# An LSTM step with the forget gate in a bank of its own, the cell by one scan per half, and o read in two pieces

## What was changed

The forget gates of both halves and both blocks in flight get one bank (`f_ps`), `ig_ps` keeps i and g, and o of half 1 lies in slot 2 of the `ig_ps` bank of half 0. In a step, the matmuls of f come first, then i and g of half 0, of half 1, then o by halves. ScalarE takes the sigmoid of f and o itself. VectorE multiplies f with the old cell (`kept`) and makes the new cell of a half by one scan over 32 elements, four slots per sequence, where before there were two operations. The bank of f is cleared by four memsets in each of 14 blocks, since it is never opened by a start flag after the warm-up.

```diff
+        f_ps = pb("f_ps", [P, 2 * KC, BT, N])
+        def o_at(q, h):
+            return o_ps[q][:, 0] if h == 0 else ig_ps[q][0][:, 2]
+        def slot(scan, i):
+            return scan[..., i:SLOTS * N:SLOTS]
...
# ScalarE, step(n, s)
+                act.wait_ge(f_summed, t)
+                nc.scalar.activation(forget[r][:], f_ps[:, KC * q:KC * q + KC, s, :], ACT.Sigmoid,
+                                     scale=unscale_reg).then_inc(forget_ready, 1)
                 for h in HALVES:
-                    act.wait_ge(gates_ready[h], t)
-                    nc.scalar.activation(tg[r][h][:, 0:3, :], ifg_ps[q][h][:, 0:3, s, :], ACT.Tanh,
-                                         scale=unscale_reg).then_inc(tg_ready[h], 1)
-                act.wait_ge(o_summed, t)
-                nc.scalar.activation(to[r][:], o_ps[q][:, 0:KC, s, :], ACT.Tanh, scale=unscale_reg)
+                    act.wait_ge(ig_summed[h], t)
+                    nc.scalar.activation(slot(scan_in[r][:, h], 2), ig_ps[q][h][:, 0:2, s, :], ACT.Tanh,
+                                         scale=unscale_reg).then_inc(ig_ready[h], 1)
                 for h in HALVES:
+                    act.wait_ge(o_summed[h], t)
+                    ins = nc.scalar.activation(so[r][:, h], o_at(q, h)[:, s, :], ACT.Sigmoid, scale=unscale_reg)
...
                     act.wait_ge(c_ready[h], t + 1)
-                    nc.scalar.activation(tc[r][h][:], tg[1 - r][h][:, 3, :], ACT.Tanh,
+                    nc.scalar.activation(tc[r][h][:], slot(cells[1 - r][:, h], 3), ACT.Tanh,
                                          scale=0.5).then_inc(tc_ready[h], 1)
...
# VectorE
+            def kept(t):
...
+                nc.vector.tensor_tensor(slot(scan_in[r][:, :, 0], 3), forget[r][:], slot(cells[r][:], 3),
+                                        ALU.mult).then_inc(kept_ready, 1)
             def cell(t, h):
-                nc.vector.scalar_tensor_tensor(out=uv[r][h][:], in0=tg[r][h][:, 0:2, :], scalar=1.0,
-                                               in1=tg[r][h][:, 2:4, :], op0=ALU.add,
-                                               op1=ALU.mult).then_inc(uv_ready[h], 1)
-                dve.wait_ge(uv_ready[h], t + 1)
-                nc.vector.scalar_tensor_tensor(out=tg[1 - r][h][:, 3, :], in0=uv[r][h][:, 1, :], scalar=0.5,
-                                               in1=uv[r][h][:, 0, :], op0=ALU.mult,
-                                               op1=ALU.add).then_inc(c_ready[h], 1)
+                dve.wait_ge(ig_ready[h], t + 1)
+                dve.wait_ge(kept_ready, t + 1)
+                nc.vector.tensor_tensor_scan(cells[1 - r][:, h], scan_in[r][:, h, 0], scan_in[r][:, h, 1], 0.0,
+                                             ALU.add, ALU.mult).then_inc(c_ready[h], 1)
...
             def step(n, s):
+                kept(t)
+                if 0 < n < NB - 1 and s < 4:
+                    zero_forget(n + 1, s)      # memset of a quarter of the dead half of f_ps
...
# TensorE, recurrence(n, q, s)
                 pe.wait_ge(hi_made[0], t)
-                hi_products(0, 0)
-                pe.wait_ge(tg_ready[1], t)
-                hi_products(0, 1)
-                pe.wait_ge(hi_made[1], t)
-                hi_products(1, 0)
-                pe.wait_ge(lo_made[0], t)
-                products(0, 0, H_lo, wh_hi)
-                products(0, 1, H_lo, wh_hi, [0])
-                pe.wait_ge(lo_made[1], t)
-                products(1, 0, H_lo, wh_hi).then_inc(gates_ready[0], 1)
-                products(0, 1, H_lo, wh_hi, [1, 2])
-                hi_products(1, 1)
-                products(1, 1, H_lo, wh_hi).then_inc(gates_ready[1], 1)
+                for h in HALVES:
+                    hi(F, h, 0)
+                    low_weight(F, h, 0)
+                pe.wait_ge(o1_read, t)
+                for gate in (G, I):
+                    hi(gate, 0, 0)
+                for gate in (G, I):
+                    low_weight(gate, 0, 0)
+                pe.wait_ge(ig_ready[1], t)
+                for gate in (G, I):
+                    hi(gate, 1, 0)
+                pe.wait_ge(hi_made[1], t)
+                for h in HALVES:
+                    hi(F, h, 1)
+                    low_weight(F, h, 1)
+                hi(G, 0, 1)
+                pe.wait_ge(lo_made[0], t)
+                for h in HALVES:
+                    lo(F, h, 0)
+                pe.wait_ge(lo_made[1], t)
+                lo(F, 0, 1)
+                lo(F, 1, 1).then_inc(f_summed, 1)
+                # i, g of half 0: the 7 matmuls left, then ig_summed[0]; of half 1: 10, then ig_summed[1]
...
+                for h in HALVES:
+                    if h == 1:
+                        pe.wait_ge(ig_ready[0], t + 1)
+                    for k in range(KC):
+                        hi(O, h, k)
+                        low_weight(O, h, k)
+                        ins = lo(O, h, k)
+                    ins.then_inc(o_summed[h], 1)
```

More of the change, by code:

```diff
@@ L116, in lstm_modulated_residual @@
         o_sb = sb("o_sb", [P, 2, D])
-        tg = [[sb(f"tg{q}{h}", [P, 4, N]) for h in HALVES] for q in range(2)]
-        to = [sb(f"to{q}", [P, KC, N]) for q in range(2)]
-        uv = [[sb(f"uv{q}{h}", [P, 2, N]) for h in HALVES] for q in range(2)]
+        SLOTS = 4
+        scan_in = [sb(f"scan_in{q}", [P, KC, 2, SLOTS * N]) for q in range(2)]
+        cells = [sb(f"cells{q}", [P, KC, SLOTS * N]) for q in range(2)]
+        forget = [sb(f"forget{q}", [P, KC, N]) for q in range(2)]
+        so = [sb(f"so{q}", [P, KC, N]) for q in range(2)]
         tc = [[sb(f"tc{q}{h}", [P, N]) for h in HALVES] for q in range(2)]
@@ L126, in lstm_modulated_residual @@
         H_lo = [sb(f"H_lo{h}", [P, WIN, WIN, N], F16) for h in HALVES]
[L130 to L138, removed]
+        ig_ps = [[pb(f"ig_ps{q}{h}", [P, 4, BT, N]) for h in HALVES] for q in range(2)]
+        f_ps = pb("f_ps", [P, 2 * KC, BT, N])
+        o_ps = [pb(f"o_ps{q}", [P, 4, BT, N]) for q in range(2)]
+        side_ps = pb("side_ps", [P, 512])
+        y_ps = side_ps[:, 0:D]
+        xT_ps = side_ps[:, D:D + KC * P]
+        r_ps = side_ps[:, D:D + KC * P]
+        free_ps = ig_ps[1][1][:].rearrange("p a t s -> p (a t s)")
+        condT_ps = free_ps[:, 0:KC * N].rearrange("p (k s) -> p k s", k=KC)
+        max_row_ps = free_ps[0:1, P:2 * P]
+        max_all_ps = free_ps[:, 2 * P:2 * P + 1]
         x_loaded = [sem(f"x_loaded{q}") for q in range(2)]
@@ L166, in lstm_modulated_residual @@
         h0_ready = sem("h0_ready")
-        first_summed = [sem(f"first_summed{h}") for h in HALVES]
+        first_f_summed = sem("first_f_summed")
+        first_ig_summed = [sem(f"first_ig_summed{h}") for h in HALVES]
         first_o_summed = sem("first_o_summed")
-        rescaled = [sem(f"rescaled{h}") for h in HALVES]
+        f_rescaled = sem("f_rescaled")
+        ig_rescaled = [sem(f"ig_rescaled{h}") for h in HALVES]
         o_rescaled = sem("o_rescaled")
-        wx_doubled = [sem(f"wx_doubled{k}") for k in range(KC)]
+        wx_halved = [sem(f"wx_halved{k}") for k in range(KC)]
         bias_ready = sem("bias_ready")
@@ L186, in lstm_modulated_residual @@
         pool_prep = sem("pool_prep")
[L188 to L191, removed]
+        f_summed = sem("f_summed")
+        ig_summed = [sem(f"ig_summed{h}") for h in HALVES]
+        o_summed = [sem(f"o_summed{h}") for h in HALVES]
+        forget_ready = sem("forget_ready")
+        ig_ready = [sem(f"ig_ready{h}") for h in HALVES]
+        kept_ready = sem("kept_ready")
+        f_zeroed = sem("f_zeroed")
+        o1_read = sem("o1_read")
         c_ready = [sem(f"c_ready{h}") for h in HALVES]
@@ L320, in _ @@
             nc.scalar.reg_load(unscale_reg, unscale[0:1, 0:1].bitcast(I32))
+            act.wait_ge(first_f_summed, 1)
+            nc.scalar.activation(forget[0][:], f_ps[:, 0:KC, 0, :], ACT.Sigmoid).then_inc(forget_ready, 1)
+            rescale(f_ps[:, 0:KC]).then_inc(f_rescaled, 1)
+            act.wait_ge(scan_set, 2 * 4)
             for h in HALVES:
-                act.wait_ge(first_summed[h], 1)
-                nc.scalar.activation(tg[0][h][:, 0:3, :], ifg_ps[0][h][:, 0:3, 0, :], ACT.Tanh).then_inc(tg_ready[h], 1)
-                rescale(ifg_ps[0][h], 3, rescaled[h])
+                act.wait_ge(first_ig_summed[h], 1)
+                nc.scalar.activation(slot(scan_in[0][:, h], 2), ig_ps[0][h][:, 0:2, 0, :], ACT.Tanh).then_inc(ig_ready[h], 1)
+                rescale(ig_ps[0][h][:, 0:2]).then_inc(ig_rescaled[h], 1)
                 if h == 0:
@@ L347, in _ @@
             for h in HALVES:
-                nc.vector.memset(tg[0][h][:, 3, :], 0.0).then_inc(c0_ready, 1)
+                nc.vector.memset(cells[0][:, h], 0.0).then_inc(c0_ready, 1)
                 for part in (H_hi, H_lo):
                     nc.vector.memset(part[h][:].rearrange("p w t s -> p (w t s)").bitcast(I32), 0).then_inc(c0_ready, 1)
+            for q in range(2):
```

(152 more changed lines are left out.)

89 lines of the change are left out of this document (47 added, 42 removed).

## The computation

```python
def step(carry, xw_t):                 # 256 steps, N = 8 sequences, H = D = 256
    prev_h, prev_c = carry
    a = xw_t + prev_h @ Wh             # xw = x @ Wx + b, all steps at once
    i = sigmoid(a[:, :H]);  f = sigmoid(a[:, H:2*H])
    o = sigmoid(a[:, 2*H:3*H]);  g = tanh(a[:, 3*H:])
    next_c = f * prev_c + i * g
    next_h = o * tanh(next_c)
    return (next_h, next_c), next_h
x = x + lstm(x, cond, Wx, Wh, b)
ys = cond / 16                         # second layer: a modulated product
d = rsqrt((ys * ys) @ (weight * weight) + 1e-8)
x = x + ((x * ys[:, None, :]) @ weight) * d[:, None, :]
```

## Baseline

| what | value |
|---|---|
| time, median of three runs (lowest to highest) | 520.34 us (520.3 to 521.94) |
| the profiled execution: its own time, its span | 519.28 us, 517.5 us |
| TensorE matmuls busy | 470.6 us, 91% of the span, 13,145 instructions |
| VectorE busy | 369.0 us, 71%, 2,734 instructions |
| ScalarE busy | 241.1 us, 47%, 1,354 instructions |
| chain that ended last, by engine | PE 60%, DVE 27%, ACT 7%, issue 5% |
| VectorE operation on 128x8 (c into `tg`), on 128x128 (Z) | 167 ns, 284 ns each |
| mean granted TensorE clock | 0.998 |

### Its profile

How to read it: one execution, slowest core, us unless ns; L and a number is a source line. 1 busy time by engine, 2 the same in 40 slices (tenths; PEclk the granted TensorE clock), 3 DMA queues, 4 the chain that set the end, 5 groups by cost and what they waited for, 6 DMA issues and landing times.

```text
span 517.5 us, 30580 instructions
## 1 busy us (share of the span) xinstructions
PE 470.6 (91%) x13145; PEld 413.0 (80%) x13145; DVE 369.0 (71%) x2734; ACT 241.1 (47%) x1354; POOL 7.4 (1%) x19
## 2 busy tenths in 40 slices
PE   8889999989999899999989999899999989999885
PEld 6878878878788788878878788788878878788774
DVE  6687677776777777677776777777677776777775
ACT  3545454454444545454454544545454454544442
POOL 5000000000000000000000000000000000000000
PEclk9999999999999999999999999999999999999999
DMA  6000000000000000000000000000000000000000
GB/s 214 14 4 4 3 25 4 3 25 4 23 4 24 4 4 25 3 25 3 4 25 4 23 5 23 4 4 25 3 24 5 3 24 4 13 4 14 3 4 23
DMA packets 5656, 8.53 MB, mean 16 GB/s; under 512 B 624, under 2 KB 5008, under 8 KB 5520
## 3 DMA queue, kind: packets, MB, share of 16 engines
q1 hardware_dynamic: 5360, 6.44, 4.1%
q10 hardware_dynamic: 160, 0.14, 0.1%
HBM read 4.48 MB, written 2.10 MB: 13 GB/s over the span
## 4 chain that ended last, share of the span: by engine, by line
PE 60%; DVE 27%; ACT 7%; issue 5%; DVEq 0%
PE ifg_ps L722 44%; DVE tg L410 11%; DVE uv L406 9%; ACT tg L291 7%; DVE H_hi L418 6%; PE o_ps L722 5%; PE ifg_ps L642 4%; PE y_ps L658 2%; PE o_ps L642 2%; PE turn_ps L623 1%; PE o_ps L779 1%; PE turn_ps L662 1%; DVE chunk_max L365 0%; PE ifg_ps L652 0%; PE ifg_ps L772 0%
## 5 line engine op out<-in xcount | busy, mean ns | idle before, releaser
L722 PE MATMUL ifg_ps<-H_hi,wh_hi 128*128 128x32 f16 x3060 | 195.5, 177 | 41.2 <-DVE H_hi L418 38.3
L722 PEld LDWEIGHTS ifg_ps<-H_hi,wh_hi 128*128 128x128 f16 x3060 | 147.2, 96 | 94.4 <-DVE H_hi L418 93.5
L291 ACT ACTIVATE tg<-ifg_ps 128x24 f32<-128x24 f32 x510 | 97.4, 191 | 217.1 <-PE ifg_ps L722 195.6
L722 PE MATMUL ifg_ps<-H_hi,wh_lo 128*128 128x32 f16 x3060 | 191.9, 176 | 0.0
L406 DVE SCALAR_TENSOR_TENSOR uv<-tg 128x16 f32<-128x16 f32 x512 | 87.9, 172 | 113.2 <-ACT tg L291 112.3
L722 PE MATMUL ifg_ps<-H_lo,wh_hi 128*128 128x32 f16 x3060 | 153.5, 176 | 0.0
L722 PEld LDWEIGHTS ifg_ps<-H_hi,wh_lo 128*128 128x128 f16 x3060 | 148.5, 96 | 0.0
L722 PEld LDWEIGHTS ifg_ps<-H_lo,wh_hi 128*128 128x128 f16 x3060 | 112.7, 96 | 0.0
L297 ACT ACTIVATE tc<-tg 128x8 f32<-128x8 f32 x510 | 104.2, 204 | 16.3
L410 DVE SCALAR_TENSOR_TENSOR tg<-uv 128x8 f32<-128x8 f32 x512 | 85.3, 167 | 17.5
L418 DVE SCALAR_TENSOR_TENSOR H_hi<-to,tc 128x8 f16<-128x8 f32 x510 | 85.3, 167 | 8.8 <-ACT tc L332 0.8
(11 more groups left out here) (108 smaller groups left out, 261.2 us busy)
## 6 DMA issues: line engine op xcount, KB each, us to landing
out_dram<-o_sb SPq DMA_DIRECT2D x16, 128.0 KB, 2.3
x_in<-in_x_dram SPq DMA_DIRECT2D x15, 128.0 KB, 2.6
wh_sb<-in_L_cond_Wh_dram SPq DMA_DIRECT2D x2, 512.0 KB, 4.6
wx_sb<-in_L_cond_Wx_dram SPq DMA_DIRECT2D x2, 512.0 KB, 6.8
w_sb<-in_L_cond_weight_dram SPq DMA_DIRECT2D x1, 256.0 KB, 7.2
x_in<-in_x_dram ACTq DMA_DIRECT2D x1, 128.0 KB, 5.5
bias_rows<-in_L_cond_b_dram SPq DMA_DIRECT2D x3, 4.0 KB
cond_sb<-in_cond_dram ACTq DMA_DIRECT2D x1, 8.0 KB
```

Of the source, the lines that this page charges most:

```text
L291: nc.scalar.activation(tg[r][h][:, 0:3, :], ifg_ps[q][h][:, 0:3, s, :], ACT.Tanh, scale=unscale_reg).then_inc(tg_ready[h], 1)
L722: ins = nc.tensor.matmul(to[:, window, :], w[:, k, cols], part[k][:, s % WIN], start=False, stop=True, skip_group_check=True)
```

## Forecast, written ahead of the run

The prediction took one serial recurrence of 256 steps, about 1.94 us a loop, as the bound. Terms summed to -0.07 us a step, -17 us over 255 steps, with about 5 us given back: 508 us, range 496 to 523.

## Timing with the edit

Slower: a run takes 0.73% more time than it did.

The changed kernel takes 524.63 us (median of five runs, 523.73 to 524.66) where the kernel before takes 520.34 us: the ratio of the runs is 1.0073 with a 95% interval of 1.0055 to 1.0092 (the two medians alone give 1.0082). The profiled execution took 524.57 us with a span of 522.7 us. The forecast was 508 us, with a range of 496 to 523.

What follows compares the result with a forecast made beforehand.

Steps and rivals of the forecast that it cites:

- a loop 0.07 us shorter in each of 255 steps: Whole recurrence loop: the sum of the terms, -0.07 us a step, -17 us over 255 steps.
- the 0.15 us that the scan was to save: VectorE cell: two dependent operations with their gap, 0.38 us, become one scan of 0.23 us, a saving of 0.15.
- One scan instead of two operations: VectorE cell: one scan over 32 elements, bounded by 0.19 and 0.30 us, taken as 0.23; half-throughput estimate 0.22.
- The forget sigmoid and its product run beside the later matmuls and just fit: ScalarE sigmoid and VectorE product of the forget gate: overlap the later matmuls and just fit; no separate cost given.
- H_lo asked for early by the new order of the matmuls: TensorE: second H_lo use after 17 matmuls, about 0.44 us, H_lo done at 0.49; matmul part about 0.10 us longer.
- That half 1's cell no longer stands in front of H_hi of half 0: VectorE before H_hi of half 0: half 1's cell leaves the path, remaining tanh(c) costs nearly as much; gives 0.02 us.
- Memsets in 56 steps and side matmuls giving back 5 us: Memsets of 56 steps and steps with side matmuls, where TensorE has little slack: give back about 5 us.
- The one way to a slower kernel that was named, 530 us: Scan of 0.30 us and forget product later than tanh: loop about 0.04 us longer, 530 us; slower overall given 0.28.

## Afterwards

### Why the prediction was wrong

**The main cause.** The forecast was 508 us, from a loop 0.07 us shorter in each of 255 steps. The measured loop of an ordinary step is 1.94 us, before and after. The scan does replace two operations, but it starts 0.10 us later than the tanh of i and g would let it, since it waits for the product of forget gate and old cell, and that leaves 0.05 of the 0.15 us that the scan was to save; the new order of the matmuls takes those 0.05. Shown by taking that dependence away: with the product written to a tile that the scan does not read (the old cell is then missing from the sum) the scan starts 0.033 us after the tanh, and the kernel takes 513.95 us against 524.63. That it did not fall to 508 or below has a second cause, a loop over H_lo of half 1, told further down.

**Point by point.**

- One scan instead of two operations: the scan was taken at 0.23 us and lasts 0.224. The Trainium skill, "DVE: opcode table, instruction layouts, handler registers and perf-mode slots", section "Datapath and trigger behaviour", says the scan runs at half throughput. The trace is in line with it: the estimate by that rule was 0.22 us.
- "The forget sigmoid and its product run beside the later matmuls and just fit": this is the step that failed. The product ends 0.034 us after the tanh of half 0, and the scan starts another 0.103 us after the product. From the end of that tanh to the end of half 0's cell it is 0.362 us, where the kernel before needs 0.409. The saving is 0.05 us, not 0.15.
- H_lo asked for early by the new order of the matmuls, taken as 0.10 us: the matmul part grew by 0.05 (tanh of half 0 starts 0.875 us after TensorE's restart, before 0.827). One more matmul in front of it is 0.025 us, and TensorE stands 0.02 us for H_lo of half 1. The direction was right and the size half of what was forecast, for the forecast took H_lo at 0.49 us after the restart, as in the kernel before, and the change itself brings it to 0.39: the cell of half 1, one scan now, is done sooner behind that of half 0. A second role of H_lo was missed, below.
- That half 1's cell no longer stands in front of H_hi of half 0 was to give 0.02 us: from cell to H_hi of half 0 it is 0.281 us, before 0.288. That gives 0.01.
- The sum of the measured terms: -0.05 for the cell, +0.05 for the matmuls, +0.01 for tanh (0.199 against 0.191 us), -0.01 behind the cell, so nothing.
- Memsets in 56 steps and side matmuls giving back 5 us: those 56 steps became 0.053 us longer, 3.0 us, but through a wait of TensorE and not through the memsets; the other steps of a block all take 1.94 us, so the side matmuls cost nothing. With TensorE's wait for the cleared bank put behind its wait for H_hi, instead of in front of it, the kernel took 521.87 us, and those steps were as long as the others. Of the 4.3 us by which the change is slower, about 3 are this, and 1.4 lie in eight steps with a late scan or right behind one (the last section).
- The one way to a slower kernel that was named, 530 us, asked for a scan of 0.30 us together with a product later than the tanh. The product was later, by 0.034 us, but the scan was short; what was not seen is how late a scan starts behind its product. The 530 also left out the 5 us that the forecast of 508 had for memsets and side matmuls.

**Why the scan starts late.** Of the 0.10 us, 0.034 are the product, which ends that much after the tanh. The other 0.07 are the order of the scan's two waits. In the changed kernel the one that ends last for half 0, that for the product, is written second, and the trace has a semaphore instruction of its own for it in front of the scan (the last section): the scan starts 0.103 us after the product's end, where an operation starts 0.033 us after the end of what its first wait is for. With half 0 waiting first for the product and half 1 only for its tanh, the scan of half 0 starts 0.068 us after the product, and the kernel takes 516.49 us, 8.1 less. More was not to be had by the order: the tanh's wait now stands second, and the scan starts 0.102 us after the tanh of half 0 (0.100 to 0.102 in nearly all steps, while from the product it varies, 0.063 to 0.072). Tanh and product end so close together that either order costs.

**What would have stood in the way next.** A second loop of 1.92 us lies right behind the first. The new order puts f first, and the sums of f need H_lo of both halves; so everything of a step behind them waits for half 1. From the end of H_lo of half 1 to the sigmoid of f it is 0.309 us, to the end of the tanh of half 1 0.624, to the scan 0.033, the scan 0.225, to tanh of c and through it 0.033 and 0.216, to H_hi 0.032 and from there to the end of H_lo 0.446: together 1.918 us. With the two waits of the scan only swapped, its scan of half 1 started 0.069 us later, and a step took 1.987 us, the sum of the two. That is why the kernel without the dependence on the forget product stopped at 1.920 us a step and not at 1.84, which would have been 498 us. With the matmuls that need H_lo moved behind others there, TensorE no longer waited for H_lo (0.10 us a step without that move) and a step fell to 1.887 us (511.64 us in all, the old cell and the product left out). Before the change H_lo of half 1 was ready at 0.717 us and its first use came after the matmuls had filled the time; it was in no loop.

**How the profile misled.** The chain of waits after the change runs through the sigmoid of o and does not show the scan at all. Scan and sigmoid of o end close together in front of tanh(c), and the chain takes one of them. In every run that moved the scan of half 0, tanh(c) started 0.033 or 0.034 us after the scan's end, in some of them while the sigmoid of o was still running, so the scan was the one that counted.

### What to carry to other kernels

Price a fused operation from when its last input arrives, not from the operations that it replaces: here the arrival of the forget product took 0.10 of the 0.15 us. In a loop across engines, write down every cycle through the data (here one over half 0 and one over H_lo of half 1) before adding up savings on one of them, for the next cycle may be only 1% shorter. Where an instruction has several waits, put the one that ends last first; where two end close together, as tanh and product here, either order costs, and only a single wait would not. A wait that an earlier instruction of the same engine has made sure of can go, as that of half 1 for the product did; what that alone was worth was not measured.

### What the runs showed of the hardware

- The order of waits that are both needed costs time even if one of them was fulfilled long before. TensorE restarted 0.314 us after H_hi of half 0 starts with the fulfilled wait in front of the wait for H_hi, and 0.224 with it behind. The scan of half 1 started 0.033 us after its tanh with that wait first, and 0.102 with it second. The forget product has three waits, the one that ends last written first, and started 0.033 us after its sigmoid. The Trainium skill, "Perfetto Trace Analysis", section "Identifying Dependency Chains", says that instructions that wait for several engines may get EventSemaphore instructions with the further waits in front of them. The trace agrees: each scan of the changed kernel has one, on the line of the wait that is written second, and so has TensorE in the 56 steps, where both waits are for VectorE (line, count, ns of one at least, in the median and at most, first and last start; the 57th on TensorE lies at the start). By the starts and ends in the traces such an instruction starts 0.037 us after the end of what it waits for; the scan follows 0.065 us after its start, the matmul 0.108. Together that is 0.102 and 0.146 us, where behind a wait that is written first it is 0.033 and 0.057.

```profile
L449 DVEq EVENT_SEMAPHORE  x512: 21/21/21, 13.0 to 516.5; - x171
```

```profile
L791 PEldq EVENT_SEMAPHORE  x57: 51/51/51, 16.6 to 462.5; - x57
```

- A few scans start late. In the changed kernel's trace six steps beyond block 0 have such a scan; in five of them it is that of half 1, 0.34 or 0.35 us after its tanh instead of 0.033. With the steps behind them this makes eight steps of 2.09 to 2.31 us, 1.4 us more in all than steps of their kind. The waits below name "issue" as the releaser, so nothing that the profile shows. The two traces in which no scan waits for the product have none of them. With a single wait for half 1 alone three are left, all of half 1 (0.24 to 0.26 us after its tanh), so the second wait by itself is not what makes them. What happens there stays open.

```profile
DVE cells L450 <- issue: 1.2, 5, 0.2
```
